# Sixteen attention turns written out, gates behind the key product, the last group's row work in pieces

## The edit

The loop of the attention turns becomes straight code of fourteen body turns, with every number known when the program is built. The key product TA goes ahead of the gate product GA on TensorE. ScalarE normalises x1 at the beginning of a turn, ahead of the key copy, and copies the gate tile behind the exponentials. VectorE computes the maxima before the head product hh and takes the statistics of x1 before the gate scan. The last group's row work is cut by batch and spread over the steps of the last part, and the loads of its rows wait for the store two groups later than before. Blank lines are left out.

```diff
--- before.py
+++ after.py
@@ -34,7 +34,7 @@
 STAGES = ("TB", "TC", "DX", "MB", "QK", "T1", "F0", "W0", "UA", "TX", "UB", "WG", "VG", "T2", "SC",
-          "GA", "WU", "TA", "WT", "O", "WD")
+          "TA", "GA", "WU", "WT", "O", "WD")
 NEW = {"TC", "TX", "VG", "GA", "TA"}
 MID = {"TB", "DX", "MB", "QK", "UA", "UB"}
 OLD = {"T1", "F0", "T2", "SC", "WT", "O"}
@@ -312,12 +312,9 @@
             turn(Banks(FIRST, 0, 0), 0, None, None, None, None, 0, 0)
             turn(Banks(SECOND, len(FIRST), 0), 1, 0, None, None, None, 1, 1)
             start = len(FIRST) + len(SECOND)
-            turn(Banks(BODY, start, 0), 2, 1, 0, None, None, 0, 2)
-            turn(Banks(BODY, start, ROUNDS), 3, 2, 1, 0, None, 1, 0)
-            with eng.Fori(0, (NG - 4) // 6) as j:
-                for k in range(6):
-                    z = 6 * j + k + 2
-                    turn(Banks(BODY, start, z * ROUNDS), z + 2, z + 1, z, z - 1, z - 2, k % 2, (k + 1) % 3)
+            for z in range(NG - 2):
+                y, w = (z - k if z >= k else None for k in (1, 2))
+                turn(Banks(BODY, start, z * ROUNDS), z + 2, z + 1, z, y, w, z % 2, (z + 2) % 3)
             turn(Banks(NEXT, start, (NG - 2) * ROUNDS), None, NG - 1, NG - 2, NG - 3, NG - 4, 0, NG % 3)
             turn(Banks(LAST, start + len(NEXT), (NG - 2) * ROUNDS), None, None, NG - 1, NG - 2, NG - 3, 1, (NG + 1) % 3)
@@ -398,8 +395,11 @@
             store(NG - 1)
             def written():
+                sp.wait_ge(q_out, 16 * (NG - 1) + 16)
+                sp.wait_ge(x_out, 16 * NG)
+
+            def all_written():
                 sp.wait_ge(q_out, 16 * NG + 16)
-                sp.wait_ge(x_out, 16 * NG)
             def turn(g, p, first, last):
                 for s in range(FB):
@@ -414,7 +414,7 @@
                             q = (p + 3) % 4
                             sp.dma_start(fx[q], grp(out, g + 3)).then_inc(f_in[q], 16)
-            feed_forward(sp, turn, {NG - 5: written})
+            feed_forward(sp, turn, {NG - 5: written, NG - 3: all_written})
             sp.wait_ge(f_done, B)
             sp.dma_start(grp(out, NG - 1), fo[1][:, :, :]).then_inc(f_out[1], 16)
             for p in range(2):
@@ -691,12 +691,13 @@
                     act.activation(fr[:, b, :], fn[:, b, :], ACT.Identity, scale=fs127[:, b:b + 1],
                                    bias=magic[:, 0:1]).then_inc(f_r, 1)
-            def normalise_rows(y):
-
-                act.wait_ge(shift_ready[3], y + 1)
-                if not isinstance(y, int) or y > 0:
-                    act.wait_ge(f_r, GB * y)
-                for b in range(GB):
+            def normalise_rows(y, batches=range(GB)):
+
+                if 0 in batches:
+                    act.wait_ge(shift_ready[3], y + 1)
+                    if not isinstance(y, int) or y > 0:
+                        act.wait_ge(f_r, GB * y)
+                for b in batches:
                     act.activation(fn[:, b, :], x3[:, b, :], ACT.Identity, scale=rs[3][:, b:b + 1],
                                    bias=shift[3][:, b:b + 1]).then_inc(f_n, 1)
@@ -710,15 +711,21 @@
                 act.wait_ge(f_q, g + 1)
                 act.dma_start(grp(rows_q, g), fq[:, :, :]).then_inc(q_out, 16)
-            def last_rows_normalised():
-                whole_rows(NG - 2)
-                normalise_rows(NG - 1)
-                store_rows(NG - 2)
-
-            def last_rows_stored():
-                scale_rows(NG - 1, range(GB))
-                whole_rows(NG - 1)
-                store_rows(NG - 1)
+            def last_rows(i):
+
+                if i == 1:
+                    whole_rows(NG - 2)
+                if i == 2:
+                    store_rows(NG - 2)
+                if 2 <= i < 2 + GB:
+                    normalise_rows(NG - 1, (i - 2,))
+                late = i - FB * (NG - 4)
+                if 0 <= late < GB:
+                    scale_rows(NG - 1, (late,))
+                if late == GB:
+                    whole_rows(NG - 1)
+                if late == GB + 1:
+                    store_rows(NG - 1)
             def turn(bank, n, m, z, y, w, p, r):
                 q = 1 - p
@@ -772,6 +779,8 @@
                 weights = isinstance(m, int) and m == 0
                 starting = isinstance(n, int) and n == 0
+                if z is not None:
+                    normalise(1, x1, z, nrm_ready[0])
                 if m is not None:
                     key_copy("TB", keyT[q][:, 1, :])
                 if n is not None:
@@ -784,7 +793,6 @@
                     o, done = filled("MB")
                     act.activation(thr[q][:, :], o[:, 0:16], ACT.Exp).then_inc(done, 1)
                 if z is not None:
-                    normalise(1, x1, z, nrm_ready[0])
                     turned_copies("T1", x1T)
                 if weights:
                     weight_copies("W0")
@@ -832,16 +840,16 @@
                                    scale=1.0 / 16.0).then_inc(done, 1)
                 if y is not None:
                     scale_rows(y, (0, 1))
-                if n is not None:
-                    o, done = filled("GA")
-                    act.activation(ncs[:, :], o[:, P:2 * P], ACT.Copy)
-                    act.activation(am[:, :], o[:, 0:P], ACT.Copy).then_inc(done, 1)
                 if z is not None:
                     for b in range(GB):
                         o, done = filled("SC", b)
                         act.wait_ge(maxed, GB * z + b + 1)
                         act.activation(ew[:, b, :], o[:, 0:P], ACT.Exp, bias=negmax[:, b:b + 1],
                                        accum_out=esum[:, b:b + 1]).then_inc(done, 1)
+                if n is not None:
+                    o, done = filled("GA")
+                    act.activation(ncs[:, :], o[:, P:2 * P], ACT.Copy)
+                    act.activation(am[:, :], o[:, 0:P], ACT.Copy).then_inc(done, 1)
                 if weights:
                     weight_copies("WU")
                 if z is not None:
@@ -886,8 +894,10 @@
                         product_t(i - 2, s + 2)
                     if s > 2 or not first:
                         scale_out(i - 3, s + 1)
-
-            feed_forward(act, ffn_turn, {0: last_rows_normalised, 2: last_rows_stored})
+                    if isinstance(i, int):
+                        last_rows(i)
+
+            feed_forward(act, ffn_turn)
             product_t(B - 2, 2)
             scale_out(B - 3, 1)
             product_t(B - 1, 3)
@@ -1080,21 +1090,29 @@
                 link(dve.tensor_scalar(w_raw[n], w_raw[n], ROUND, 1.0, ALU.subtract, ALU.min))
                 dve.tensor_scalar(w_tern[n], w_raw[n], -1.0, None, ALU.max).then_inc(tern, 1)
-            def row_steps(y):
-
-                dve.wait_ge(f_n, GB * y + GB)
-                dve.tensor_reduce(famax[:, :], fn[:, :, :], AX.X, ALU.max,
-                                  apply_absolute_value=True).then_inc(f_am, 1)
-                dve.wait_ge(f_am, y + 1)
+            def row_max(y, batches):
+                some = slice(batches[0], batches[-1] + 1)
+                dve.wait_ge(f_n, GB * y + batches[-1] + 1)
+                dve.tensor_reduce(famax[:, some], fn[:, some, :], AX.X, ALU.max,
+                                  apply_absolute_value=True).then_inc(f_am, len(batches))
+
+            def row_scales(y):
+                dve.wait_ge(f_am, GB * y + GB)
                 dve.tensor_scalar(fscale[:, :], famax[:, :], Q_EPS, None, ALU.max).then_inc(f_sc, 1)
                 dve.wait_ge(f_sc, 3 * y + 1)
                 dve.reciprocal(fainv[:, :], fscale[:, :]).then_inc(f_sc, 1)
+            def row_back(y):
                 for k in range(2):
                     dve.tensor_scalar(back[:, bass.ds(y * GB, GB), k], fscale[:, :], mean_abs[:, 1 + k:2 + k],
                                       1.0 / 127.0, ALU.mult, ALU.mult).then_inc(fsc1, 1)
                 dve.wait_ge(f_sc, 3 * y + 2)
                 dve.tensor_scalar(fs127[:, :], fainv[:, :], 127.0, None, ALU.mult).then_inc(f_sc, 1)
+
+            def row_steps(y):
+                row_max(y, range(GB))
+                row_scales(y)
+                row_back(y)
             dve.wait_ge(x_in[0], 16)
             statistics(0, xg[:, 0, :, :], 0)
@@ -1200,12 +1218,6 @@
                     dve.tensor_scalar(gneg[:, :, :], gneg[:, :, :], 0.0, None, ALU.max).then_inc(gstep, 1)
                 if isinstance(n, int) and n == 0:
                     part_sum(3)
-                if m is not None:
-                    dve.wait_ge(h_rstd, m + 1)
-                    dve.wait_ge(h_scaled, GB * m + GB)
-                    heads = hh[:, :, :].rearrange("p b (h d) -> p (b h) d", h=NH)
-                    dve.tensor_tensor(heads, heads, hr[:, :].unsqueeze(2).broadcast_to([P, GB * NH, DH]),
-                                      ALU.mult).then_inc(h_out, 1)
                 if n is not None:
                     dve.wait_ge(gstep, 4 * n + 4)
                     dve.wait_ge(g_log, n + 1)
@@ -1219,8 +1231,17 @@
```

(27 more changed lines are left out.)

## The computation

```python
x = x + mlstm(layernorm(x), ctx, ctx, igate_w, igate_b, fgate_w, fgate_b, out_w)
x = x + layernorm(x) @ (ternary(w0) * mean_abs(w0)).T
x = x + softmax((layernorm(x) @ Wq) @ (ctx @ Wk).T / 16) @ (ctx @ Wv)
x = x + bitlinear(silu(bitlinear(h, w_gate)) * bitlinear(h, w_up), w_down)   # h = layernorm(x)

# mlstm, per batch and each of 4 heads of 64 columns
ig, fg = concat(q, k, v) @ igate_w.T + igate_b, concat(q, k, v) @ fgate_w.T + fgate_b
cs = cumsum(log_sigmoid(fg)); cs_shift = cs moved by one
log_D = where(lower triangle, cs - cs_shift.T, -inf) + ig.T
max_log_D = max(log_D, -1); D = exp(log_D - max_log_D)
C = (q @ k.T / 8) * D
h = (C / (max(abs(sum(C)), exp(-max_log_D)) + 1e-8)) @ v
h_norm = (h - mean(h)) / sqrt(var(h) + 1e-5) * (1 + out_w)

# bitlinear: rows to whole numbers up to 127 by their maximum, weights to -1, 0, 1
xq = clip(round(x * 127 / max(abs(x))), -128, 127) * max(abs(x)) / 127
```

## Baseline

| | |
|---|---|
| time, median of 3 runs | 762.22 us |
| the profiled execution | 761.56 us, span 759.8 us |
| busy, share of the span | PE 90%, DVE 82%, ACT 76%, POOL 52% |
| chain that ended last | PE 56%, ACT 22%, DVE 13%, issue 6% |

### One profiled run, no edit

The page is one execution under the profiler, slowest core; times in us unless marked ns, Lnnn a source line. Parts: engine busy times, 40 slices in busy tenths (PEclk is TensorE's granted clock), DMA queues, the critical chain, the costliest instruction groups (busy, mean ns, idle before and its releaser), DMA issues.

```text
span 759.8 us, 16211 instructions
## 1 busy us (share of the span) xinstructions
PE 683.4 (90%) x4942; PEld 520.6 (69%) x4942; DVE 622.4 (82%) x1629; ACT 574.1 (76%) x1298; POOL 393.1 (52%) x618
## 2 busy tenths in 40 slices
PE   5889999999999989899899999975788999999996
PEld 4677786886877867678688687763455566666664
DVE  4786789888898898688988889886488899999994
ACT  3448587887887978679788788775587788888885
POOL 2363463555544734456355564452146566666665
PEclk9969999999999999999999999988799999999999
DMA  9101012122021221212212201012413424244421
GB/s 301 61 1 57 29 56 85 40 73 82 18 84 43 71 85 43 60 41 72 84 36 78 76 24 56 16 43 58 139 35 105 114 79 131 76 131 93 120 76 57
DMA packets 72663, 55.56 MB, mean 73 GB/s; under 512 B 20093, under 2 KB 72318, under 8 KB 72582
## 3 DMA queue, kind: packets, MB, share of 16 engines
q1 hardware_dynamic: 64134, 50.37, 22.2%
q10 hardware_dynamic: 8448, 4.20, 1.9%
HBM read 29.39 MB, written 20.97 MB: 66 GB/s over the span
## 4 chain that ended last, share of the span: by engine, by line
PE 56%; ACT 22%; DVE 13%; issue 6%; POOL 1%; ACTq 1%; DMA 0%; DVEq 0%; POOLq 0%
PE bank L632 10%; PE bank L521 7%; PE bank L597 7%; PE bank L582 7%; ACT nrm L734 7%; PE bank L649 5%; ACT D L782 4%; PE bank L618 4%; ACT raw L700 4%; DVE C L1279 3%; PE bank L641 3%; DVE hmax L1282 2%; PE bank L512 2%; PE bank L590 2%; ACT vg L771 2%
## 5 line engine op out<-in xcount | busy, mean ns | idle before, releaser
L933 POOL TENSOR_TENSOR rs<-ve,minus_half 128x4 f32<-128x4 f32 x64 | 64.7, 1010 | 171.9 <-DVE ve L1060 170.4
L632 PE MATMUL bank<-WGU,fqT 128*128 128x512 bf16 x512 | 126.7, 388 | 10.9 <-ACT D L866 5.0
L1279 DVE SCALAR_TENSOR_TENSOR C<-bank,fback,D 128x1024 f32<-128x1024 f32 x64 | 82.1, 1283 | 15.7 <-ACT D L866 11.2
L632 PEld LDWEIGHTS bank<-WGU,fqT 128*128 128x128 bf16 x512 | 49.0, 99 | 65.4 <-DVE C L1279 15.0
L866 ACT ACTIVATE D<-bank,fback 128x1024 f32<-128x1024 f32 x64 | 71.3, 1114 | 22.6 <-PE bank L632 21.8
L870 ACT ACTIVATE fhT<-bank 128x1024 f16<-128x1024 f16 x64 | 65.5, 1024 | 19.8 <-PE bank L641 19.0
L1282 DVE TENSOR_REDUCE hmax<-C 128x1 f32<-128x1024 f32 x64 | 78.1, 1220 | 2.2
L552 PE MATMUL bank<-WX,qcT 128*128 128x268 f32 x256 | 75.1, 417 | 0.0
L734 ACT ACTIVATE nrm<-x,shift,rs 128x256 f32<-128x256 f32 x128 | 66.9, 617 | 7.6 <-POOL shift L940 7.6
L1006 POOL TENSOR_SCALAR wtmp<-C,hscale 128x1024 f32<-128x1024 f32 x64 | 71.7, 1121 | 0.3 <-issue 0.2
L1054 DVE BATCH_NORM_STATS2 st<-x 128x6 f32<-128x256 f32 x192 | 67.2, 412 | 0.9 <-DVE x L1253 0.3
(11 more groups left out here) (176 smaller groups left out, 1633.5 us busy)
## 6 DMA issues: line engine op xcount, KB each, us to landing
out_dram<-x SPq DMA_DIRECT2D x32, 512.0 KB, 3.2
xg<-in_x_dram SPq DMA_DIRECT2D x16, 512.0 KB, 3.5
cg<-in_ctx_dram SPq DMA_DIRECT2D x16, 512.0 KB, 5.0
rows_q<-fq ACTq DMA_DIRECT2D x16, 256.0 KB, 2.3
xg<-out_dram SPq DMA_DIRECT2D x8, 512.0 KB, 4.6
cg<-out_dram SPq DMA_DIRECT2D x8, 512.0 KB, 4.9
raw<-in_L_ffn_w_gate_dram SPq DMA_DIRECT2D x1, 1024.0 KB, 9.1
x<-in_L_ffn_w_up_dram SPq DMA_DIRECT2D x1, 1024.0 KB, 11.5
```

Of the source, the lines that this page charges most:

```text
L632: mm = pe.matmul(ps[k + half], fqT[:, s, c, :], WGU[:, c, which, half * 512:(half + 1) * 512], start=(c == 0), stop=(c == EC - 1))
L1279: dve.scalar_tensor_tensor(out=fh[:, s % 2, :], in0=up, scalar=fback[:, p, s % FB, 1:2], in1=fsil[:, s % 2, :], op0=ALU.mult, op1=ALU.mult ...
```

## A guess before measuring

TensorE, busy 28.4 of 30.3 us in a middle turn, was taken to limit the new order's gain to about 1.9 us a turn. The terms gave 762.2 - 11 - 4.8 + 1.2 - 2 = 745.6 us; forecast 745 us, range 735 to 755.

## Measured

Faster: a run takes 2.5% less time than it did.

The changed kernel takes 742.33 us (median of 4 runs, 741.37 to 744.45) against 762.15 us before: ratio 0.9749, 95% interval 0.9731 to 0.9766. The profiled execution took 741.37 us, its span is 739.6 us.

The account below looks back on a forecast made before the run.

Parts of the forecast that it names:

- A turn becomes 0.8 us shorter: Middle attention turn: with the new order the first feed-forward product F0 starts about 0.8 us earlier than before.
- the two waits that were named: TensorE's idle time in a middle turn: 1.26 us before the gate product, expected to vanish, and 0.44 us before T1.
- The ring that the prediction drew: Turn's new chain: gate tile, maxima, hh, x1 sum, statistics, shift, normalisation, key copy, content copies, exponentials D, T1 copies, F0.
- bounded the gain by TensorE's idle time: Middle turn: TensorE is busy 28.4 of 30.3 us, so the new order can win at most about 1.9 us.
- Fourteen such turns, 11 us: Attention part: the 0.8 us gain per turn, over 14 body turns, makes 11 us.
- Writing the loop out gives back 4.8 us at its back edge: Attention loop's one back edge: that turn's period is about 4.8 us longer, and straight code wins the whole 4.8 us.
- 1.2 us lost in the second last turn: Second last turn: the head product now lies between the maxima and the x1 sum, about 1.2 us lost.
- 2 us at the start of the last part: Feed-forward start: whole-row copy (1.05 us) and row maxima (1.13 us), in pieces, fit partly into gaps, about 2 us won.
- The way to the other side: Straight code stalls instruction delivery about every third turn and later exponentials keep the ring long: about 770 us; slower 0.04.
- Its second half: Attention turns: the exponentials, 1.3 us later behind the normalisation, keep the ring as long as it is.

## Looking back

### Why the prediction came out as it did

The time was forecast as 745 us (735 to 755) and is 742.33 us. Faster was right, and the size was near, but that is in part luck: the sum came near it with terms that missed on both sides, and it left out an interplay that is larger than any of them. The main cause of the gain is that the new order and the straight code work together: the straight code alone makes the attention part 2.3 us shorter (the last part begins at 539.9 instead of 542.2 us), the new order within the loop makes it 3.2 us longer (545.4 us), and both make it 13.4 us shorter (528.8 us). Each figure is from one trace; the medians of whole kernels point the same way: the loop written out alone brings 2.0 us, and the rest of the change without it 4.6 us, which is less than the last part brings by itself. The other 6.9 us come from the last group's row work in pieces (217.6 us from the start of the last part to the end before, 210.8 us after).

**A turn becomes 0.8 us shorter.** Right for most turns: 30.31 us became 29.39 us, and the two waits that were named (1.26 us before the gate product, 0.44 us before T1, the transposition of the normalised x1) are gone. The ring that the prediction drew is the one that the chain of waits after shows from the gates through maxima, the head product hh, x1, statistics and the shift to the normalisation and the copies behind it. From there the chain goes over TensorE (2.13 us for QK, the products of queries and keys, 1.02 us for T1, then F0) and not over the exponentials D and the T1 copies, as the prediction had it. The prediction also bounded the gain by TensorE's idle time, but the named waits add up to 1.70 us a turn before and 1.69 us after: the gain is in T1, whose eight products followed ScalarE's normalisation one by one and took 1.96 us, and take 1.09 us now, time that had counted as busy. What the prediction left out is a wait of 0.72 us before DX, the small products that spread the running maxima: the x3 additions now come late on VectorE and free the banks late. With the normalisation alone put back behind the exponentials, a turn took 30.25 us and the kernel 747.87 us; so the earlier gates and hh by themselves bring next to nothing, and the early normalisation cashes them in, since it uses the time in which ScalarE would wait for DX. The other moves (the key product ahead of the gate product, the order of VectorE's steps, ScalarE's later gate copy) were not tried one by one.

**Fourteen such turns, 11 us.** The attention turns brought 8.6 us beside the hole: from the first to the last gate step 459.94 us before and 446.45 us after, less the 4.88 us of the hole. This term was 2.4 us too large, because two early turns lasted 31.2 us. In them VectorE's first gate steps overlapped vaug, four differences on GpSimd, and took 0.45 and 0.52 us instead of 0.19 and 0.17, DX waited 1.05 us, and the QK products took 3.4 and 3.6 us instead of 2.1. The granted clock was 0.66 from 125 to 130 us, 0.50 from 126 to 129 us, and 1.00 before and after. The Trainium skill (TensorE: Matmul & The Clock Gate, "What's actually happening") names these two states of the clock, 1.2 and 2.4 GHz. The low clock costs more than the overlap itself: the next turn had the same overlap and the same waits with QK at 2.13 us, and lasted 29.73 us. With vaug held until two gate steps were done, nothing else changed, all these turns took 29.3 us and the kernel 737.16 us. On the overlap the Trainium skill (SBUF — State Buffer, "SBUF: two separate sides") says that VectorE and GpSimd share a port pair, and that of two operations that need it the one that starts first has it for the whole instruction and "the other fully blocks". The trace agrees for vaug: the addition of the gate bias, issued 0.21 us behind it, ended at 113.51 us, about one vaug of 0.58 us after 112.85. It does not agree for the other GpSimd operation: the power (hr), 2.90 us long from 259.66 us on, was under way when the same addition took 0.19 us (spans on GpSimd are rough, though).

**Writing the loop out gives back 4.8 us at its back edge.** The hole was read rightly (35.19 against 30.31 us) and is gone. It held a wait of 2.87 us and, behind it, a key product of 3.23 instead of 1.72 us (granted clock 0.50 from 307.5 to 309.5 us). But to count it as the whole effect was wrong twice. With the loop written out alone the kernel took 759.6 us against 761.6 us, as each turn grew from 30.31 to 30.44 us and the start from 82.8 to 84.2 us. With the loop put back into the changed kernel it took 757.0 us: not a hole of 5 us but 14 to 15 us, because in the loop form the wait before DX was 0.94 to 1.40 us instead of 0.72 and the QK products ran at the low clock in 9 of 14 turns (3.1 to 3.7 us against 2.1). Seven turns with slow QK products give 8.1 of the 16.5 us between the two traces, the back edge 3.8 us. Holding vaug there as well brought it only to 754.8 us, so the overlap is not the main thing that the loop form suffers from; why its turns wait longer before DX stays open. The prediction took order and loop as two terms that add; they don't.

**1.2 us lost in the second last turn.** From the last gate step to the first product of the last part it is 60.32 us before and 60.53 us after: 0.2 us, so this term was 1 us too large.

**2 us at the start of the last part.** The mechanism was right, the size wrong: 6.9 us. The second to fifth groups there took 57.0 us and take 49.9 us now, while a group in the middle takes 12.3 us. The prediction counted only two pieces of the chain, 1.05 and 1.13 us, and missed the largest, 3.1 us of ScalarE's scaling and copying of the last group's rows, which stand in the same chain at 585.04 us. With the row work alone put back in lumps the last part took 10.1 us more, which is over the 6.9 us, and the kernel 751.63 us: ScalarE's lump is 3.1 us in front of a gate activation, the engines behind it, which hand over to each other step by step, lose the same time, and the granted clock was 0.72 in the 6 us from 547 and from 579 us, where it is 1.00 with the work in pieces.

The way to the other side, that instruction delivery stalls again and again in the straight code, did not show: no turn from the sixth on is over 29.7 us. Its second half, that the later exponentials keep the ring long, didn't show either (29.39 us).

### What to carry to other kernels

When work is reordered, write down for each engine which bank or tile it now frees later, and look for the wait that this makes; here the earlier gates alone ended in a new wait of 1.05 us, and only the early normalisation used it. A change of order and a change of loop form should be measured in all four combinations: each alone was worth 2 us or less than nothing here, both together 13 us in the same part. Row work that is put in one lump between the steps of a tightly coupled chain cost more than its own length here, and behind the idle time that it made on TensorE the granted clock was low as well (0.72 over 6 us); in pieces it cost nearly nothing (49.9 us for four groups, against 12.3 us for a group in the middle).

### What the runs showed of the hardware that was not expected

- The granted clock of TensorE fell in single turns, to 0.66 over a stretch of 5 us, and came back each time, behind waits of 0.36, 1.05 and 0.60 us on an otherwise busy TensorE; the QK products behind them took 3.4 and 3.6 us instead of 2.1. Behind the same three waits one turn later they took 2.13 us, so the waits alone do not decide it. In the kernel with the normalisation put back (waits of 0.36 us and of 1.05 us before DX, none before QK) no turn showed it.
- A slow QK was followed by an overlap: from the third turn on, in the changed kernel and with its loop put back, VectorE's first gate step took 0.42 to 0.46 us beside vaug in every turn behind a slow QK and 0.19 us in every other. In the changed kernel the wait before DX was 1.05 us instead of 0.72 in the turns with the overlap, and the clock fell again in two of three. That each turn so brings on the next is argued. Shown is that a wait of 0.2 us added on GpSimd ended it and brought 4.7 us (737.16 us), and that with the loop put back the same wait ended the overlap but not the low clock (8 of 14 QK stages over 3 us).
- Steps of VectorE on 128x16 and 128x32 elements take 0.17 to 0.19 us alone and 0.43 to 0.54 us beside GpSimd's tensor operation of 128x256. The kernel before paid this in nearly every turn.
- Attention turns without any loop, on five engines, cost no visible instruction delivery: the kernel's instruction queues moved 0.62 and 0.29 MB, against 0.66 and 0.34 MB with the loop.
